# Decoder layer on 8 cores: input rows and first query chunk loaded in halves, norm by sequence, turned rows in two PSUM banks

**Trace summary.** One profiled execution on the slowest core, in us unless ns is written; L12 is line 12 of the kernel. 1 busy time (PEld: TensorE's weight loads), 2 busy tenths in 40 slices (PEclk: granted clock), 3 DMA queues, 4 the chain that ended last, 5 costly groups with the idle time before them and its releaser, 6 DMA issues.

```text
span 209.5 us, 4120 instructions; the slowest of 8 cores (208.9 to 209.6 us)
## 1 busy us (share of the span) xinstructions
PE 199.6 (95%) x1477; PEld 184.4 (88%) x1477; DVE 149.0 (71%) x293; ACT 134.8 (64%) x312; POOL 108.7 (52%) x99
## 2 busy tenths in 40 slices
PE   2999989999998999999999998999999999999995
PEld 1799779988996988788889998999999999999993
DVE  2227599999998775878878776758767675566652
ACT  2278686978789656699988744665636546655430
POOL 1174250684195186664685635567445545577400
PEclk9999999999999999999999999999999999999999
DMA  4999976852500000830005499515744531000001
GB/s 106 279 353 307 335 254 158 274 154 75 153 1 0 3 0 11 188 119 0 3 3 150 116 276 331 181 28 194 234 157 148 176 126 52 0 3 0 5 0 50
DMA packets 7492, 26.20 MB, mean 125 GB/s; under 512 B 1072, under 2 KB 1968, under 8 KB 7472
## 3 DMA queue, kind: packets, MB, share of 16 engines
q1 hardware_dynamic: 7184, 25.83, 39.8%
q10 hardware_dynamic: 288, 0.11, 0.2%
HBM read 25.67 MB, written 0.26 MB: 124 GB/s over the span
## 4 chain that ended last, share of the span: by engine, by line
PE 81%; DVE 11%; ACT 3%; DMA 2%; issue 1%; POOL 0%; DVEq 0%; ACTq 0%
PE bank L111 20%; PE bank L113 19%; PE bank L112 19%; PE bank L998 5%; PE bank L1082 3%; PE bank L1012 3%; PE bank L917 2%; PE bank L1161 2%; PE bank L1196 2%; ACT s_probs L515 2%; DMA s_X<-x 2%; PE bank L971 1%; DVE s_woL L651 1%; DVE s_sums L710 1%; PE bank L1201 1%
## 5 line engine op out<-in xcount | busy, mean ns | idle before, releaser
L424 POOL TENSOR_TENSOR s_probs<-s_probs,s_rinv 128x512 f32<-128x512 f32 (+1 forms) x17 | 16.8, 990 | 24.8 <-DVE s_rinv L684 24.8
L766 DVE TENSOR_TENSOR s_act<-bank,s_silu 128x512 f32<-128x512 f32 x16 | 11.0, 688 | 15.5 <-PE bank L113 15.5
L430 POOL TENSOR_TENSOR s_item_rstd<-s_item_var,s_neghalf 128x4 f32<-128x4 f32 x16 | 16.1, 1009 | 11.0 <-DVE s_item_var L712 10.6
L111 PE MATMUL bank<-s_wdnH,s_innerL 128*128 128x256 f32 x64 | 18.2, 284 | 0.0
L112 PE MATMUL bank<-s_wdnL,s_innerH 128*128 128x256 f32 x64 | 18.1, 283 | 0.0
L113 PE MATMUL bank<-s_wdnH,s_innerH 128*128 128x256 f32 x64 | 18.1, 283 | 0.0
L578 ACT ACTIVATE s_silu<-bank 128x512 f32<-128x512 f32 x16 | 9.6, 597 | 12.4 <-PE bank L113 12.4
L759 DVE TENSOR_TENSOR s_wdnL<-s_raw,s_wdnH 128x512 fp32r<-128x512 f32 x16 | 15.7, 982 | 2.5 <-ACT s_wdnH L561 2.4
L585 ACT ACTIVATE s_innerH<-bank 128x512 fp32r<-128x512 f32 x16 | 9.5, 596 | 11.2 <-DVE bank L776 11.2
L440 POOL TENSOR_TENSOR s_wgu3L<-s_raw,s_wgu3H 128x512 fp32r<-128x512 f32 x8 | 11.2, 1425 | 8.6 <-ACT s_wgu3H L554 8.6
L440 POOL TENSOR_TENSOR s_wgu0L<-s_raw,s_wgu0H 128x512 fp32r<-128x512 f32 x8 | 11.1, 1408 | 7.2 <-ACT s_wgu0H L554 7.2
(11 more groups left out here) (247 smaller groups left out, 780.6 us busy)
## 6 DMA issues: line engine op xcount, KB each, us to landing
s_raw<-experts SPq DMA_DIRECT2D x16, 768.0 KB, 5.5
s_stage<-attn SPq DMA_DIRECT2D x17, 512.0 KB, 9.5
s_stage<-fold SPq DMA_DIRECT2D x8, 384.0 KB, 3.7
s_X<-x SPq DMA_DIRECT2D x1, 256.0 KB, 3.3
s_stage<-ctx SPq DMA_DIRECT2D x1, 256.0 KB, 6.1
s_raw<-shared SPq DMA_DIRECT2D x1, 256.0 KB, 2.7
out<-s_X SPq DMA_DIRECT2D x2, 128.0 KB, 1.7
s_router<-router SPq DMA_DIRECT2D x1, 66.0 KB, 2.3
```

Of the source, the lines that this page charges most:

```text
L111: nc.tensor.matmul(out, ll, rh, start=start, stop=False, skip_group_check=True)
L424: nc.gpsimd.tensor_tensor(probs, probs, unit_slot("rinv", u)[:, heads_of(i)].unsqueeze(2).to_broadcast(list(probs.shape)), ALU.mult).then_ ...
L430: nc.gpsimd.tensor_tensor(item_slot("item_rstd", r), item_slot("item_var", r), s["neghalf"][:], ALU.pow).then_inc(sem["item_rstd_ready"], 1)
L766: nc.vector.tensor_tensor(s["act"][:, d % ACT_RING, :], up_ps[d % 2][:], s["silu"][:, d % PAIRED, :], ALU.mult).then_inc(sem["act_ready"], 1)
```

**Timings so far.**

| what | value |
| --- | --- |
| time, median of 3 runs | 212.5 us (212.24 to 213.16) |
| profiled execution: its own time, its span on the slowest core | 211.76 us, 209.6 us |
| TensorE busy | 199.6 us, 95% of the span |
| VectorE, ScalarE, GpSimd busy | 149.0, 134.8, 108.7 us |
| chain that ended last | PE 81%, DVE 11%, ACT 3%, DMA 2%, issue 1% |

**Task.**

```python
# x (16, 128, 256), ctx (16, 128, 128), all float32
x = x + attn(layernorm(x), Wq, Wk, Wv, Wg, Wd, Wo)     # 16 query heads, 4 key heads, causal, gated bias on the keys
x = x + xattn(layernorm(x), ctx, Wq, Wk, Wv, Wo, gq, gk)  # 16 heads, rms norm of q and k
x = x + ffn(layernorm(x), ...)                         # router, 64 experts, top 8, and a shared expert

# the start of attn, where the change acts:
q_flat, k_flat, v_flat = h @ Wq, h @ Wk, h @ Wv        # h = layernorm(x)
bias = sigmoid(q_flat @ Wg) * (v_flat @ Wd)            # decides which keys are kept (bias > 0)
```

**Patch.**

`x` is loaded in two transfers, one per sequence: the first on SyncE's queue, the second on ScalarE's, ahead of `ident`. `wgd` moves from ScalarE's queue to SyncE's, behind the first four chunks. The first query chunk is laid out by halves and loaded in two transfers; `whole_query(0)` waits for the first half alone. The reciprocal root of each sequence's variance is an operation of its own on GpSimd, and VectorE finishes the first sequence's moments before it begins the second's statistics. The turned rows go to two banks, one for each 128 columns of `D`; ScalarE copies the first to `x_whole` and VectorE the second. Ahead of the turning there are two unused products in place of three, which no longer wait for `ident`; the one behind it is 128 columns wide in place of 256.

```diff
 # SyncE
-                sp.dma_start(s["X"][:], a["x"].rearrange("b p d -> p b d")).then_inc(sem["x_loaded"], 16)
+                sp.dma_start(s["X"][:, 0, :], a["x"][0]).then_inc(sem["x_loaded"], 16)
...
+                    if chunk == ("wq", 0):
+                        sp.dma_start(stage(chunk)[:, 0:KT * TOK], source[:, 0:KT * TOK]).then_inc(sem["first_half"], 16)
+                        sp.dma_start(stage(chunk)[:, KT * TOK:], source[:, KT * TOK:]).then_inc(staged[STAGE_OF[c]], 16)
+                        continue
                     sp.dma_start(stage(chunk), source).then_inc(staged[STAGE_OF[c]], 16)
                     if c == LASTING - 1:
+                        sp.dma_start(s["wgd"][:].rearrange("p k n -> p (k n)"), a["wgd"]).then_inc(sem["wgd_loaded"], 16)
...
 # GpSimd
-                first_norms(), low("wq", 1), ...
+                norm(0), norm(1), low("wq", 1), ...
 # ScalarE
                 def job(name, i):
                     act.wait_ge(sem["job_done"], JOB[(name, i)] + 1)
+                    if name == "rows1":
+                        act.wait_ge(sem["x_whole_ready"], 1)
+                        act.wait_ge(sem["second_whole"], 1)
...
                 def whole_rows():
 
-                    act.wait_ge(sem["job_done"], JOB[("rows1", 0)] + 1)
-                    nc.scalar.activation(s["x_whole"][:].rearrange("p k n -> p (k n)"), job_source(("rows1", 0)), ACT.Copy).then_inc(sem["x_whole_ready"], 1)
+                    act.wait_ge(sem["first_turned"], 1)
+                    nc.scalar.activation(s["x_whole"][:, 0, :], job_ps[0][:, 0:TOK], ACT.Copy).then_inc(sem["x_whole_ready"], 1)
...
+                act.dma_start(s["X"][:, 1, :], a["x"][1]).then_inc(sem["x1_loaded"], 16)
                 act.dma_start(s["ident"][:], a["ident"]).then_inc(sem["ident_loaded"], 16)
-                act.dma_start(s["wgd"][:].rearrange("p k n -> p (k n)"), a["wgd"]).then_inc(sem["wgd_loaded"], 16)
 # VectorE
+                def second_rows():
+
+                    dve.wait_ge(sem["job_done"], JOB[("rows1", 0)] + 1)
+                    nc.vector.tensor_copy(s["x_whole"][:, 1, :], t_ps[:, 0:TOK]).then_inc(sem["second_whole"], 1)
...
-                stats(0), stats(1), moments(0), moments(1), rows(0), rows(1), job("rows1", 0), ...
+                stats(0), moments(0), stats(1), moments(1), rows(0), rows(1), second_rows(), job("rows1", 0), ...
 # TensorE
+                def first_rows(b):
+
+                    pe.wait_ge(sem["ident_loaded"], 16)
+                    pe.wait_ge(sem["ln_xn"], b + 1)
+                    for kt, ps in enumerate((job_ps[0], t_ps)):
+                        mm = nc.tensor.transpose(ps[:, b * P:(b + 1) * P], s["xn"][:, b, kt * P:(kt + 1) * P], s["ident"][:])
+                        if b == SEQS - 1:
+                            mm.then_inc((sem["first_turned"], sem["job_done"])[kt], 1)
...
                 def whole_query(i):
 
-                    chunk_loaded(pe, ("wq", 0))
+                    if i == 0:
+                        pe.wait_ge(sem["first_half"], 16)
+                    else:
+                        chunk_loaded(pe, ("wq", 0))
                     pe.wait_ge(sem["x_whole_ready"], 1)
+                    pe.wait_ge(sem["second_whole"], 1)
...
-                def warm_up(count):
+                def warm_up(count, width=D):
 
                     pe.wait_ge(sem["x_loaded"], 16)
                     for _ in range(count):
-                        nc.tensor.matmul(s_ps[0][:, 0:D], s["X"][:, 0, 0:P], s["X"][:, 1, :], start=True, stop=True, skip_group_check=True)
+                        nc.tensor.matmul(s_ps[0][:, 0:width], s["X"][:, 0, 0:P], s["X"][:, 0, 0:width], start=True, stop=True, skip_group_check=True)
...
-                pe.wait_ge(sem["ident_loaded"], 16)
-                warm_up(3), turn_rows("rows1", 0), warm_up(1), whole_query(0), whole_query(1), query(2), ...
+                warm_up(2), first_rows(0), first_rows(1), warm_up(1, P), whole_query(0), whole_query(1), query(2), ...
```

More of the change, by code:

```diff
@@ L213 @@
 SEMAPHORES = """
-x_loaded ident_loaded wgd_loaded cap_loaded gains_loaded consts_set gain_ready
+x_loaded x1_loaded first_half ident_loaded wgd_loaded cap_loaded gains_loaded consts_set gain_ready
 ln_stats ln_mv ln_var ln_rstd ln_xn
 w_hi w_lo_dve w_lo_pool job_done job_hi job_lo
-wide_zero wgd_wide vd_folded vd_ready x_whole_ready gather_ready parts_done parts_taken gd_done gate_clamped gate_exp_ready chain mask_spread mask_ready
+wide_zero wgd_wide vd_folded vd_ready x_whole_ready gather_ready parts_done parts_taken gd_done first_turned second_whole gate_clamped gate_exp_ready chain mask_spread mask_ready
 s_done logits_ready nmax_ready exp_ready rinv_ready probs_ready t_done pT_hi pT_lo pv_done oT_hi oT_lo wo_done x_added
@@ L295, in job_source @@
             ps = job_bank(job)[:]
+            if name == "rows1":
+                return s["x_whole"][:].rearrange("p k n -> p (k n)")
             if name in ("rows2", "rows3"):
@@ L405, in norm @@
                     nc.gpsimd.tensor_tensor(ln_slot("rstd", i, 1), ln_slot("var", i, 1), s["neghalf"][:, 0:1], ALU.pow).then_inc(sem["ln_rstd"], 1)
-                def first_norms():
-                    pool.wait_ge(sem["ln_var"], SEQS)
-                    nc.gpsimd.tensor_tensor(s["rstd"][:, 0:SEQS], s["var"][:, 0:SEQS], s["neghalf"][:, 0:SEQS], ALU.pow).then_inc(sem["ln_rstd"], SEQS)
                 def low(name, g):
@@ L465, in _ @@
                 pool.wait_ge(sem["consts_set"], 1)
-                first_norms(), low("wq", 1), low("wq", 2), widen_gates(), low("wq", 3), low("wv", 0), low("wo", 3), low("cwk", 0), normalise(0)
+                norm(0), norm(1), low("wq", 1), low("wq", 2), widen_gates(), low("wq", 3), low("wv", 0), low("wo", 3), low("cwk", 0), normalise(0)
                 low("cwk", 1), item_norm(0), normalise(1), low("cwq", 0), normalise(2), item_norm(1), normalise(3), normalise(4), item_norm(2)
@@ L628, in stats @@
                         dve.wait_ge(sem["wo_done"], PIECES)
-                    if i == 0:
-                        dve.wait_ge(sem["x_loaded"], 16)
+                    if i < SEQS:
+                        dve.wait_ge(sem[("x_loaded", "x1_loaded")[i]], 16)
                     if SEQS <= i < LAST_NORM:
@@ L831, in key_biases @@
                     nc.vector.tensor_tensor(s["madd"][:], s["bias0"][:], s["keep_neg"][:], ALU.add).then_inc(sem["chain"], 1)
-                stats(0), stats(1), moments(0), moments(1), rows(0), rows(1), job("rows1", 0), low("wq", 1), low("wq", 2), low("wq", 3), pick_rows()
-                low("wk", 0), low("wv", 0), take_delta(), low("wo", 0), gather_rows(), low("wo", 1), take_parts(), low("wo", 2), clamp_gates()
-                key_biases(), low("wo", 3), low("cwk", 0), low("ctx", 0), mask(0), row_max(0), job("v", 0), job("v", 1), mask(1), invert(0)
@@ L836, in _ @@
[L836 to L847, removed]
+                stats(0), moments(0), stats(1), moments(1), rows(0), rows(1), second_rows(), job("rows1", 0), low("wq", 1), low("wq", 2), low("wq", 3)
@@ new lines, in _ @@
+                pick_rows(), low("wk", 0), low("wv", 0), take_delta(), low("wo", 0), gather_rows(), low("wo", 1), take_parts(), low("wo", 2)
+                clamp_gates(), key_biases(), low("wo", 3), low("cwk", 0), low("ctx", 0), mask(0), row_max(0), job("v", 0), job("v", 1), mask(1)
+                invert(0), row_max(1), job("fold", 0), row_max(2), invert(1), sums(0), job("fold", 1), p_lo(0), row_max(3), key_gain(), job("fold", 2)
+                scale(0), o_lo(0), invert(2), p_lo(1), sums(1), job("fold", 3), row_max(4), o_lo(1), p_lo(2), invert(3), scale(1), job("fold", 4)
@@ new lines, in _ @@
+                sums(2), row_max(5), job("fold", 5), o_lo(2), p_lo(3), invert(4), row_max(6), job("fold", 6), invert(5), scale(2), o_lo(3), p_lo(4)
+                row_max(7), add(0), invert(6), stats(2), moments(2), sums(3), o_lo(4), p_lo(5), rows(2), job("fold", 7), scale(3), job("rows2", 0)
+                p_lo(6), o_lo(5), invert(7), sums(4), sums(5), scale(4), scale(5), o_lo(6), p_lo(7), sums(6), o_lo(7), scale(6), row_max(8), sums(7)
+                add(1), stats(3), moments(3), scale(7), invert(8), rows(3), sums(8), row_max(9), job("rows2", 1), scale(8), sums(9), row_max(10)
@@ new lines, in _ @@
+                invert(9), scale(9), sums(10), p_lo(8), scale(10), sums(11), o_lo(8), row_max(11), p_lo(9), invert(10), scale(11), sums(12)
+                invert(11), scale(12), sums(13), row_max(12), o_lo(9), scale(13), sums(14), p_lo(10), down_low(0), invert(12), scale(14), p_lo(11)
+                o_lo(10), row_max(13), sums(15), o_lo(11), row_max(14), p_lo(12), invert(13), scale(15), add(2), stats(4), invert(14), moments(4)
+                p_lo(13), o_lo(12), row_max(15), p_lo(14), rows(4), invert(15), o_lo(13), p_lo(15), job("rows3", 0), p_lo(16), o_lo(14)
@@ L849, in _ @@
```

(25 more changed lines are left out.)

**Predicted.** The head's path to 9.23 us, where TensorE waits, was taken as the bound. Savings of 0.6 to 1.0 (x), 0.25 (copy) and perhaps 0.1 us (unused products), called 1.2, gave 211.3 us, range 210.3 to 212.8.

**Outcome.** Slower: a run takes 0.8% more time than it did.

The changed kernel takes 214.19 us (median of 5, 213.81 to 214.36) against 212.35 us before (median of 5, 212.03 to 213.16): ratio 1.008, 95% interval 1.0057 to 1.0104. It is 1.8 us slower, where 1.2 us faster was forecast.

A forecast was written before the change was run, and what follows sets the result against it.

The forecast's parts named there:

- the cut of unused matmuls: Head, TensorE: the shorter row of unused products saves little, perhaps 0.1 us, as the turnings began 0.2 us behind first xn.
- the way to the other side: TensorE's clock rises after the whole queries begin; all eight at the lower level cost about 3.7 us: 215.0 us, chance 0.13.
- the two moved loads: Head loads: x in halves on two queues lands 0.6 to 1.0 us sooner; wgd is wanted only at 14.6 us.
- x sooner by 0.6 to 1.0 us: Start of the head: x halved on two queues, both halves landing 0.6 to 1.0 us sooner.
- The norm by sequence: Root on GpSimd comes twice, the first hidden behind the second sequence's statistics; counted as nothing.
- The split copy for 0.25 us: Copy to x_whole after the turnings falls from 0.60 to about 0.35 us on two engines at once: 0.25 us.
- Nothing downstream eats the gain: After the head: low parts for queries 3 to 7 ready 1 to 2 us ahead, other loads move along; little lost.

**Why the prediction was wrong.**

The forecast was 211.3 us, 1.2 us faster; measured were 214.19 us, 1.8 us slower than 212.35. Two costs in the head made the difference, and neither was in the sum. The first step that failed was the cut of unused matmuls, booked as a saving of 0.1 us with its price in clock left out of the sum; the second was the queue, where only the loads that were meant to move were followed. Of the 2.9 us between forecast and result, 1.0 us goes when the cut is undone; the other 1.9 us stays. The late identity matrix took the gain of the earlier rows away and cost time of its own; how the 1.9 us divide between the two, no run here separates.

**The main cause of the slower time is TensorE's clock: with fewer unused matmuls ahead of the whole float32 queries, these ran partly at the 1.2 GHz level.** They took 3.69 to 4.21 us on the eight cores before and 4.52 to 5.99 us after; on the slowest core that is 1.7 of the 2.3 us by which they ended later. With this cut alone made in the kernel before, the time went from 212.52 to 213.76 us (ratio 1.0041, interval 1.0012 to 1.007), and the whole queries took 4.63 to 5.85 us on all cores; with it alone undone in the changed kernel, the time went from 214.19 to 213.23 us (not side by side). The 0.1 us that was booked for it did appear: with the cut alone the turnings of the rows (TensorE's transposes) began 2.7 us after the first statistics, against 2.8 us.

The prediction had this as the way to the other side, with all eight matmuls at the lower level, 215.0 us and a chance of 0.13. The mechanism was right, the chance too low, and the price twice what was measured: 3.7 us against 1.7 us on the slowest core, as about half of them ran there. That 215.0 us lies near 214.19 us is partly luck, since it also subtracts the gain of 1.2 us, which did not come.

The profile before had the warning, on the other cores: on the slowest core the four turnings took 0.67 us, already at the higher level, but on the other seven 0.95 to 1.06 us. On five of them the last unused matmul took 0.90 to 1.06 us, against 0.60 us at the higher level: the clock rose only during it or behind it, and there was nothing to cut. A late load adds to this: with the unused matmuls restored, four cores still had whole queries of 4.96 to 5.38 us, those on which TensorE had stood idle for 0.9 to 2.0 us, waiting for the identity matrix.

The Trainium skill, page "TensorE: Matmul & The Clock Gate", section "What's actually happening", says that the lower clock is the state at rest and that activity releases it. By that rule the unused products were work with a purpose; the trace agrees, 641 ns a record in the first half of the whole queries against 399 ns in the second, on the slowest core of the changed kernel.

**The second cause is the place of the identity matrix.** Putting the second half of x ahead of it on ScalarE's queue made it land 4.5 to 6.9 us after its issue in place of 2.8 to 4.0 us, and on the slowest core TensorE stood idle for 2.04 us until it came, though the second normalised row was ready 1.5 us ahead of it. The prediction spoke of the two moved loads, x and the gate weights, and never of the matrix that moved behind them: that term was missing from the sum. Without the second transfer and with the unused matmuls back, no core waited and the kernel took as long as the one before (212.4 us both, ratio 0.9988, interval 0.9931 to 1.0045).

With the two loads swapped it was the second half of x that came 4.4 to 6.7 us after its issue, and the kernel took 215.93 us. With the first weight chunk held back until the matrix had landed, that took 2.5 to 3.7 us on all cores, with the order on ScalarE's queue as in the changed kernel. So the small transfer is late through the weight chunks that move beside it, and not by its place on the queue alone. The Trainium skill, page "DMA: Bandwidth & Descriptors", section "Issuing engines are not separate DMA queues", says that transfers started by different engines run on the same 16 DMA engines and interleave; the traces agree in that chunks issued by SyncE delayed a transfer issued by ScalarE (with the unused matmuls restored, the matrix took 4.9 to 7.2 us beside the chunks and 2.5 to 3.7 us with them held back).

The kernel before held a sign of this too. There the gate weights `wgd` stood second on ScalarE's queue; on its slowest core (transfer, queue, kind and count, size, us from issue to landing):

```profile
s_ident<-ident ACTq DMA_DIRECT2D x1, 64.0 KB, 4.0
s_wgd<-wgd ACTq DMA_DIRECT2D x1, 40.0 KB, 6.3
```

Over the eight cores the second one took 6.1 to 7.7 us. Its rows are shorter (320 bytes against 512), so this is a warning and no proof, but the identity matrix was moved to that place.

**x sooner by 0.6 to 1.0 us: right, at its lower edge.** The first statistics began at 4.10 us in the median of the eight cores before and at 3.52 us after, 0.6 us sooner; on the slowest core of each it was 4.98 and 3.98 us, but core 0 before was the one with the latest x.

**The norm by sequence counted as nothing: too little.** On the slowest cores, from the first statistics to the second normalised row it took 2.96 us before (4.98 to 7.94) and 2.65 us after (3.98 to 6.63), 0.3 us less.

**The split copy for 0.25 us: too much.** The copies take 0.38 and 0.42 us, but VectorE's begins 0.22 us behind ScalarE's, so the pair ends 0.64 us after its start, where the one copy took 0.60. What is gained is that ScalarE's half need not wait for the last turning: from the first turning to the first whole query it took 1.73 us after against 1.84 us on the same core before, both with the turnings at the lower clock level, 0.1 us.

**Nothing downstream eats the gain: right, and it holds for a loss.** The 2.3 us by which the whole queries end later are the 2.2 us of span. The gain of the head comes through as well, where it is there: in the run with the unused matmuls back, three cores whose matrix came 5.2 to 5.7 us after its issue had spans of 208.4 to 208.6 us, against 208.9 to 209.6 us before. What failed here was to take one core for the kernel. The landing of a small transfer varied by over 2 us from core to core, and the time is that of the core where it came last.

**What to carry to other kernels.**

A load that moves up a queue moves another down: before two transfers are put on one queue, ask for each of them what waits for it, and what bulk traffic starts beside the second. Count unused matmuls ahead of a TensorE stretch as part of the clock's rise, and look at the durations on every core before they are cut: with 1.5 of four cut, the stretch behind them went from 3.7 to 4.2 us to 4.6 to 5.9 us. With eight cores and a maximum as the metric, a term that varies from core to core enters the sum with its worst case.

**What the runs showed of the hardware.**

- A 64 KB transfer that landed within 2.4 to 4.0 us of its issue where it stood first on its queue took 4.5 to 7.2 us where it stood second beside the first chunks of weights, and 2.5 to 3.7 us as second with the chunks held back.
- The DMA engines move little for a while in the head. From 3 to 6 us in core 1 of the changed kernel they moved 78, 99 and 105 GB/s, with 315 GB/s from 6 to 7 us (second column the length, then PE busy, PEclk, DMA share, GB/s), and the late `ident` falls into it. The kernel before has such a stretch too, 34 GB/s from 4 to 5 us on its core 1, but there x and `ident` had landed. What makes it was not found.

```profile
3.00:4.00 1.00, 0.01 (x1) 1.00 1.44 78
4.00:5.00 1.00, 1.00 (x2) 1.00 0.68 99
5.00:6.00 1.00, 1.00 (x3) 1.00 0.61 105
6.00:7.00 1.00, 0.07 (x1) 1.00 0.99 315
```

- The clock column shows 1.00 from the start of the span, also where records take 634 to 700 ns. What shows in it is a fall from the higher level: on one core with the unused matmuls back (0.50 from 11 to 13 us, after an idle stretch of 2.03 us that ended at 8.46 us), on one with the unused matmuls back and `ident` ahead of x (0.50 from 11 to 13 us, after idle stretches of 1.80 and 0.45 us), and on two cores with the chunks held back (0.50 from 15 to 17 us, after waits of 1.9 and 2.3 us for weights). At the head of a kernel the level is read from the durations.
